# Second experts layer: part of the normalising, the row compares and the list of experts on GpSimd, choice of experts by halves

## The edit

Units 1, 3 and 7 of the eight are normalised by GpSimd, and VectorE skips them. The choice of two experts, eleven operations on all 32 tiles, is done for the first 16 tiles and then for the other 16. In the compares GpSimd makes the row compare of every odd unit, one operation for each of its eight tiles, where VectorE makes one for the whole unit. GpSimd also makes `expert_of`, in 8 compares, 3 additions and 2 more operations, ahead of the gathers. VectorE has one `memset` of a small table more, which signals that the second half's scale is there.

```diff
@@ -1704,12 +1704,22 @@
         if gated:
             gate = [sb(f"gate{n}", [P, nf, P]) for n in range(2)]
 
-        norm_ready, xhat_ready = sem("norm_ready"), sem("xhat_ready")
+        end_normed, xhat_ready, xhat_pool = sem("end_normed"), sem("xhat_ready"), sem("xhat_pool")
+        first_half = lambda u: u < UNITS // 2
+        units_by = lambda pool, end: len([u for u in range(end) if (u in BY_POOL) == pool])
+
+        def wait_xhat(eng, u):
+            if u in BY_POOL:
+                eng.wait_ge(xhat_pool, units_by(True, u + 1))
+            else:
+                eng.wait_ge(xhat_ready, units_by(False, u + 1))
+
         rows_stored = [sem(f"rows_stored{n}") for n in range(4)]
         xt_made, xt_taken = sem("xt_made"), sem("xt_taken")
         lt_made, lt_taken, logits_made = sem("lt_made"), sem("lt_taken"), sem("logits_made")
         route, counted, ranked = sem("route"), sem("counted"), sem("ranked")
         hot_made, hot_act, hot_tile, tabled, listed = (sem(n) for n in ("hot_made", "hot_act", "hot_tile", "tabled", "listed"))
+        rows_hot, rows_hot_pool, fetch = sem("rows_hot"), sem("rows_hot_pool"), sem("fetch")
         known, leaned, weighted = sem("known"), sem("leaned"), sem("weighted")
         gathered = [sem(f"gathered{n}") for n in range(GATHERS)]
         y_stored = [sem(f"y_stored{n}") for n in range(OUTS)]
@@ -1721,7 +1731,8 @@
         lt_bank, logits_bank = core.bank[2:4], core.bank[4:6]
         rank_cols = TILES * EXPERTS
         turn_bank, hid_bank, y_bank = core.bank[0:2], core.bank[2:6], core.bank[6:8]
-        CHOSEN, COUNTED, PLACED = 14, 16, 28
+        CHOSEN, COUNTED, PLACED = 25, 27, 39
+        BY_POOL = (1, 3, 7)
 
         order = []
         for b in range(FILLED):
@@ -1736,7 +1747,7 @@
             @block.sync
             def _(sp):
                 for u in range(UNITS):
-                    sp.wait_ge(xhat_ready, u + 1)
+                    wait_xhat(sp, u)
                     sp.dma_start(by_token(rows)[:, u * UNIT:(u + 1) * UNIT], xhat[u % 4][:]).then_inc(rows_stored[u % 4], DMA_INC)
                 for b in range(FILLED):
                     sp.wait_ge(y_taken, place[b] + 1)
@@ -1746,7 +1757,36 @@
 
             @block.gpsimd
             def _(pool):
+                for u in BY_POOL:
+                    if not first_half(u):
+                        pool.wait_ge(end_normed, 1)
+                    if u >= 4:
+                        pool.wait_ge(rows_stored[u % 4], DMA_INC)
+                        pool.wait_ge(xt_made, u - 3)
+                    for t in range(UNIT):
+                        at = u * UNIT + t
+                        ins = nc.gpsimd.tensor_scalar(xhat[u % 4][:, t], core.x[:, at], core.mean[:, at:at + 1],
+                                                      core.rstd[:, at:at + 1], ALU.subtract, ALU.mult)
+                    ins.then_inc(xhat_pool, 1)
                 arrived(core, pool, "route")
+                pool.wait_ge(route, PLACED)
+                for q in range(1, UNITS, 2):
+                    g = slice(8 * q, 8 * q + 8)
+                    for m in range(8 * q, 8 * q + 8):
+                        ins = nc.gpsimd.tensor_scalar(row_hot[:, m], w["route_iota"][:], split[:, 1, m:m + 1], None, ALU.is_equal)
+                    ins.then_inc(rows_hot_pool, 1)
+                for e in range(EXPERTS):
+                    ins = nc.gpsimd.tensor_scalar(passed[:, :, e], w["route_blocks"][0:1], ends[0:1, e:e + 1], None, ALU.is_ge)
+                ins.then_inc(fetch, 1)
+                left = EXPERTS
+                for n in range(3):
+                    left //= 2
+                    pool.wait_ge(fetch, n + 1)
+                    nc.gpsimd.tensor_tensor(passed[:, :, 0:left], passed[:, :, 0:left], passed[:, :, left:2 * left], ALU.add).then_inc(fetch, 1)
+                pool.wait_ge(fetch, 4)
+                nc.gpsimd.tensor_scalar(expert_f[:], passed[:, :, 0], EXPERTS - 1.0, float(first_e), ALU.min, ALU.add).then_inc(fetch, 1)
+                pool.wait_ge(fetch, 5)
+                nc.gpsimd.tensor_copy(expert_of[:], expert_f[:]).then_inc(known, 1)
                 for n in range(4):
                     pool.wait_ge(rows_stored[n], UNITS // 4 * DMA_INC)
                 pool.wait_ge(listed, 1)
@@ -1764,6 +1804,9 @@
                 for u in range(UNITS):
                     if u == UNITS // 2:
                         some_links(to_end, NORM_LINKS)
+                        nc.vector.memset(table[:], 0.0).then_inc(end_normed, 1)
+                    if u in BY_POOL:
+                        continue
                     if u >= 4:
                         dve.wait_ge(rows_stored[u % 4], DMA_INC)
                         dve.wait_ge(xt_made, u - 3)
@@ -1785,6 +1828,9 @@
                 shape = [P, TILES, EXPERTS]
                 wide = lambda v: v.unsqueeze(2).to_broadcast(shape)
                 per_expert = lambda v: v.unsqueeze(1).to_broadcast(shape)
+                half_shape = [P, TILES // 2, EXPERTS]
+                half_wide = lambda v: v.unsqueeze(2).to_broadcast(half_shape)
+                half_reverse = w["route_reverse"][:].unsqueeze(1).to_broadcast(half_shape)
                 for n2 in range(2):
                     dve.wait_ge(logits_made, UNITS // 2 * (n2 + 1))
                     made = logits_bank[n2][:].rearrange("p (t e) -> p t e", e=32)[:, :, 0:EXPERTS]
@@ -1794,14 +1840,15 @@
                             logits[:, part], made, w["moe3_rb"][:].unsqueeze(1).to_broadcast([P, TILES // 2, EXPERTS]), ALU.add))
                     else:
                         link(nc.vector.tensor_copy(logits[:, part], made))
-                for k in range(2):
-                    if k == 1:
-                        link(nc.vector.scalar_tensor_tensor(logits[:], one_hot[:, 0], MASKED, logits[:], ALU.mult, ALU.add))
-                    link(nc.vector.tensor_reduce(best[:, k], logits[:], AX, ALU.max))
-                    link(nc.vector.tensor_tensor(match[:], logits[:], wide(best[:, k]), ALU.is_equal))
-                    link(nc.vector.tensor_tensor(match[:], match[:], per_expert(w["route_reverse"][:]), ALU.mult))
-                    link(nc.vector.tensor_reduce(first[:], match[:], AX, ALU.max))
-                    link(nc.vector.tensor_tensor(one_hot[:, k], match[:], wide(first[:]), ALU.is_equal))
+                    for k in range(2):
+                        if k == 1:
+                            link(nc.vector.scalar_tensor_tensor(logits[:, part], one_hot[:, 0, part], MASKED, logits[:, part],
+                                                                ALU.mult, ALU.add))
+                        link(nc.vector.tensor_reduce(best[:, k, part], logits[:, part], AX, ALU.max))
+                        link(nc.vector.tensor_tensor(match[:, part], logits[:, part], half_wide(best[:, k, part]), ALU.is_equal))
+                        link(nc.vector.tensor_tensor(match[:, part], match[:, part], half_reverse, ALU.mult))
+                        link(nc.vector.tensor_reduce(first[:, part], match[:, part], AX, ALU.max))
+                        link(nc.vector.tensor_tensor(one_hot[:, k, part], match[:, part], half_wide(first[:, part]), ALU.is_equal))
                 nc.vector.tensor_tensor(apart[:], best[:, 1], best[:, 0], ALU.subtract).then_inc(leaned, 1)
                 link(nc.vector.tensor_tensor(chosen[:].rearrange("p (t e) -> p t e", e=EXPERTS), one_hot[:, 0], one_hot[:, 1], ALU.add))
                 assert n[0] == CHOSEN
@@ -1833,9 +1880,10 @@
                     g = slice(8 * q, 8 * q + 8)
                     nc.vector.tensor_tensor(in_block[:, g], w["route_iota"][:, 0:BLOCKS].unsqueeze(1).to_broadcast([P, 8, BLOCKS]),
                                             split[:, 0, g].unsqueeze(2).to_broadcast([P, 8, BLOCKS]), ALU.is_equal).then_inc(hot_made, 1)
-                    nc.vector.tensor_tensor(row_hot[:, g], w["route_iota"][:].unsqueeze(1).to_broadcast([P, 8, P]),
-                                            split[:, 1, g].unsqueeze(2).to_broadcast([P, 8, P]), ALU.is_equal).then_inc(hot_made, 1)
-                    dve.wait_ge(hot_made, 2 * q + 1)
+                    if q % 2 == 0:
+                        nc.vector.tensor_tensor(row_hot[:, g], w["route_iota"][:].unsqueeze(1).to_broadcast([P, 8, P]),
+                                                split[:, 1, g].unsqueeze(2).to_broadcast([P, 8, P]), ALU.is_equal).then_inc(rows_hot, 1)
+                    dve.wait_ge(hot_made, q + 1)
                     for m in range(8 * q + ACT_TILES, 8 * q + 8):
                         ins = nc.vector.tensor_scalar(block_hot[:, m, 1], in_block[:, m], m % TILES + 1.0, None, ALU.mult)
                     ins.then_inc(hot_tile, 1)
@@ -1846,12 +1894,6 @@
                 link(nc.vector.tensor_tensor(dest_f[:], dest_f[:], padding[:], ALU.add))
                 link(nc.vector.tensor_scalar(source[:], dest_f[:], SLOT_ROWS - 1.0 + PAD_TOKEN, None, ALU.add))
```

(13 more changed lines are left out.)

## The computation

```python
x = hidden_states
router_logits = jnp.einsum('bth,eh->bte', x, router_w)
topk_values, topk_indices = jax.lax.top_k(router_logits, TOP_K)   # TOP_K = 2, 8 experts
topk_weights = jax.nn.softmax(topk_values.astype(jnp.float32), axis=-1).astype(x.dtype)
h1 = jnp.einsum('bth,efh->btef', x, w1) + b1
h1 = jax.nn.gelu(h1, approximate=False)
expert_outputs = jnp.einsum('btef,ehf->bteh', h1, w2) + b2
...
mixed_output = jnp.sum(topk_expert_outputs * topk_weights[..., None], axis=2)
```

## Where the time went without the edit

| what | value |
|---|---|
| time, median of 3 runs | 1500.21 us (1497.72 to 1505.64) |
| time of the profiled execution | 1502.57 us |
| its span | 1500.8 us |
| busy share PE / DVE / ACT / POOL | 86% / 68% / 59% / 38% |
| 906.6 to 921.3 us, units normalised and logits made: DVE busy | 10.2 of 14.7 us, POOL 0 |
| 921.3 to 933.3 us, choice and places: DVE busy | 9.8 of 12.0 us, POOL 0 |
| 933.3 to 950.2 us, compares: DVE / ACT / PE busy | 16.6 / 12.3 / 10.8 of 16.9 us, POOL 0 |
| granted clock of TensorE in 906.6 to 913.0 / 913.0 to 917.0 / 917.0 to 921.3 | 0.50 / 0.61 / 1.00 |
| granted clock of TensorE in 926.6 to 933.3 / 933.3 to 950.2 us | 0.50 / 0.80 |
| 955 to 1085 us, experts: PE busy | 126.8 of 130 us, clock 0.97 |

### Its profile

One profiled execution on the slowest core, in us unless ns is written; L12 is line 12 of the kernel. 1 busy time (PEld: TensorE's weight loads), 2 busy tenths in 40 slices (PEclk: granted clock), 3 DMA queues, 4 the chain that ended last, 5 costly groups with the idle time before them and its releaser, 6 DMA issues. The chain is left out here.

```text
span 1500.8 us, 43570 instructions
## 1 busy us (share of the span) xinstructions
PE 1294.6 (86%) x17135; PEld 1100.8 (73%) x17143; DVE 1014.4 (68%) x2619; ACT 889.4 (59%) x2064; POOL 569.5 (38%) x553
## 2 busy tenths in 40 slices
PE   6999999979999997999159985799956889888994
PEld 5898999966888895877025553699935667788994
DVE  7788898764444333998867786655559888763446
ACT  4666666643444453998736652566635566625884
POOL 3443343330000001333246660476457344453662
PEclk9999999999999998999579996899987888999997
DMA  6511100029999000331000001122222111012335
GB/s 196 190 37 31 37 27 3 3 56 142 145 152 101 1 1 20 121 114 33 1 18 20 20 6 57 35 76 71 60 59 61 33 42 36 29 36 69 95 87 188
DMA packets 148825, 94.13 MB, mean 63 GB/s; under 512 B 56240, under 2 KB 136624, under 8 KB 148112
## 3 DMA queue, kind: packets, MB, share of 16 engines
q1 hardware_dynamic: 139984, 73.51, 24.1%
q0 software_dynamic: 8640, 17.84, 4.0%
HBM read 51.32 MB, written 39.99 MB: 61 GB/s over the span
## 5 line engine op out<-in xcount | busy, mean ns | idle before, releaser
L1756 POOL DMA_INDIRECT moe_x_rows<-moe_rows,moe_source x71 | 85.5, 1204 | 87.1 <-DVE moe_source L1848 51.5
L439 POOL TENSOR_TENSOR wide_probs<-wide_probs,wide_key_mask 128x512 f32<-128x512 f32 x44 | 63.7, 1467 | 120.3 <-ACT wide_probs L623 120.3
L919 POOL TENSOR_TENSOR attn_col_bd<-attn_col_t,group_mask_sb 128x1024 f32<-128x1024 f32 x32 | 60.6, 1893 | 110.0 <-ACT attn_row_t L1150 110.0
L2464 DVE TENSOR_TENSOR moe_hidden<-banks,moe_gate 128x256 f32<-128x256 f32 x103 | 43.1, 423 | 80.8 <-ACT moe_gate L2661 77.5
L889 POOL MEMSET attn_v_bd<- 128x576 f32 x2 | 1.2, 614 | 250.8 <-POOLq L168 250.8
L2273 POOL DMA_INDIRECT moe_results<-moe_y_rows,moe_until_blocks x71 | 68.8, 968 | 49.9 <-issue 29.7
L2076 POOL DMA_INDIRECT moe_rows<-moe_xhat,moe_slot x64 | 62.2, 972 | 60.2 <-DVE moe_slot L2401 41.2
L3280 ACT ACTIVATE moe_router<-banks,moe_rb_sb 128x512 f32<-128x512 f32 x64 | 41.4, 689 | 63.1 <-PE banks L3413 45.4
L2226 POOL DMA_INDIRECT moe_until_blocks<-moe_results,moe_slot x64 | 60.9, 952 | 43.5 <-POOLq L168 25.4
L2885 PE MATMUL banks<-moe_xb_t,moe_until_blocks 128*128 128x128 f32 x568 | 75.0, 275 | 0.0
L2885 PEld LDWEIGHTS banks<-moe_xb_t,moe_until_blocks 128*128 128x128 f32 x568 | 69.0, 192 | 0.0
(11 more groups left out here) (464 smaller groups left out, 4324.2 us busy)
## 6 DMA issues: line engine op xcount, KB each, us to landing
moe_rows<-route_empty_sb SPq DMA_DIRECT2D x8, 2624.0 KB, 25.2
attn_ctx<-in_ctx_t SPq DMA_DIRECT2D x48, 128.0 KB, 2.1
moe_until_blocks<-moe_rows SPq DMA_DIRECT2D x71, 66.0 KB, 1.9
moe_pack_sb<-in_moe_pack SPq DMA_DIRECT2D x8, 578.0 KB, 4.2
moe_results<-moe_y_rows SPq DMA_DIRECT2D x71, 64.0 KB, 1.5
moe_w_sb<-in_moe_w SPq DMA_DIRECT2D x2, 2048.0 KB, 7.2
moe_until_back<-moe_results SPq DMA_DIRECT2D x16, 256.0 KB, 5.7
moe_pack_sb<-in_moe_pack SPq DMA_DIRECT2D x9, 384.0 KB, 4.9
```

Of the source, the lines that this page charges most:

```text
L439: nc.gpsimd.tensor_tensor(some, some, keys, ALU.mult).then_inc(masked, 1)
L919: nc.gpsimd.tensor_tensor(col_bd[:], col_t[u.parity][:].unsqueeze(1).to_broadcast(shape), w["group_mask"][:].unsqueeze(2).to_broadcast(sha ...
L1756: nc.gpsimd.indirect_dma_start(x_rows[b % GATHERS][:], None, rows, bass.IndirectOffsetOnAxis(ap=source[:, b:b + 1], axis=0)).then_inc(gath ...
L2464: nc.vector.tensor_tensor(hidden[m % DEEP][:].rearrange("p f t -> p (f t)"), hid_bank[m % DEEP][:, hid_cols:2 * hid_cols], gate[m % DEEP][ ...
```

## Measured

New time over old: 1.0112, so slower.

| | before | changed |
|---|---|---|
| median of 10 runs | 1502.01 us (1493.44 to 1506.24) | 1518.71 us (1514.10 to 1520.49) |
| ratio | | 1.0112, 95% interval 1.0091 to 1.0134 |
| profiled execution: its own time, its span | 1502.57, 1500.8 us | 1517.26, 1515.5 us |

The changed kernel is slower by 16.8 us (1502.0 times 0.0112; 13.7 to 20.1 by the interval). The prediction said 4.6 us faster.

What follows compares the result with a forecast made beforehand. A VectorE chain, with short TensorE and ScalarE steps, was taken to bound some 46 us before the second experts layer's gathers. Choice 1.1, normalising 0.3 and row compares 3.2 sum to 4.6 us: 1495.6 us, 8 in 10 between 1491.5 and 1500.5.

Steps and rivals of the forecast that it cites:

- the stretch of compares: Row compares before the second experts layer: with four compares off VectorE, ScalarE becomes the limit and 3.2 us are saved.
- the price of a GpSimd compare: Row compares on GpSimd: 32 of 128 columns at about 0.3 us each, like its bf16 copy, 10 us in all.
- The list: List of experts on GpSimd: about 4 us, done near 947.5, before the list of sources at 949.
- The choice by halves: Choice of experts on VectorE: the first half fills idle time, about 1.1 us come off, for 2.4 us more work.
- The normalising: Normalising before the choice, paced by TensorE at its low clock: GpSimd's three units bring perhaps 0.3 us.
- The relief of VectorE and ScalarE: Row compares: VectorE needs 12.0 us, down from 16.6; ScalarE, busy 12.3 us, becomes the limit, its eighth unit ending near 946.9.
- The way to the other side: Row compares: at 0.73 us each GpSimd's 32 take 23.4 us, giving 1506.3 us; slower by over 0.5% had chance 0.08.
- The likeliest case: Whole kernel: 4.6 us saved, 1495.6 us, with GpSimd's row compares at about 0.3 us each.

## Looking back

### Why the prediction was wrong

**Main cause.** GpSimd's 32 row compares took 27.0 us, where the prediction had 10, and TensorE waited for them instead of for ScalarE: the stretch of compares went from 16.9 to 27.2 us where it was forecast to shrink to 13.7. With these compares back on VectorE and all else as changed, the kernel took 1499.8 us, ratio 0.9988 (0.9968 to 1.0008) to the kernel before; with them on GpSimd it took 1518.7, ratio 1.0112. The list of experts, which GpSimd makes after the compares, added 3.9 us to the 10.3 of that stretch, because the compares ended so late.

**The step that failed** was the price of a GpSimd compare: "about 0.3 us each, as its bf16 copy of that shape". Two things were wrong in it.

- Alone it costs 0.58 us, twice the copy's 0.29. The copy reads one tensor and nothing else; the compare also reads a value per partition and works on it; which of these makes it dearer is not shown. VectorE does the same 128 columns in 0.15 us (1.21 for eight tiles). The Trainium skill (GPSIMD Engine Reference, 4.1 Engine selection) says of elementwise work on GpSimd that "1-input is roughly line-rate". This trace doesn't bear that out for a compare of 128 columns, which takes 0.58 us against VectorE's 0.15.
- Beside VectorE's wide compares it took 1.1 and 2.2 us by turns, because it had to wait until they were over. With the places read from PSUM, so that VectorE's compares had one input in SBUF in place of two, all 32 took 0.60 us at the median, 18.65 us in all: waiting for VectorE was 8.3 of the 27.0 us. The Trainium skill (SBUF — State Buffer, Who interferes with whom) has this as a rule, that a VectorE instruction with two SBUF inputs contends with a GpSimd instruction that reads SBUF, and the runs agree.

The first part alone turns the gain of this stretch into a loss. With the places read from PSUM, no GpSimd compare took longer than 0.64 us, and the stretch still took 18.9 us where it took 16.9 with nothing moved. That kernel took 1507.4 us, ratio 1.0045 (1.0010 to 1.0079), and of the 5.5 us by which its gathers started late, 2.0 are these compares and 3.9 the list behind them, less 0.4 saved earlier.

**The list.** The prediction gave GpSimd's list of experts 4 us and had it done before the list of source tokens, which the gathers need too. This overlap failed as well: the list took 6.4 us, and as the compares ended late, it stood between them and the first gather, in the queue that also issues the gathers. With the list alone back on VectorE the first gather came 4.0 us sooner, and the kernel took 1509.5 us. In the kernel before, VectorE made this list beside the first gathers, and the prediction said that taking it away from there brings nothing. Nothing in the runs speaks against that: with all row compares on VectorE, the first gather came 46.3 us after the layer's first normalising operation with the list and three units of normalising on GpSimd, and 45.75 with both on VectorE.

**The choice by halves** was forecast at 1.1 us and brought 1.0: with it alone, the operation behind the choice started 19.1 us after the first normalising operation, where it had been 20.1. This step was right, and invisible in the time (1500.7 us, ratio 0.9988, 0.9966 to 1.0010). Its extra work was put at 2.4 us and is 2.0: 24 operations at 0.32 us are 7.7, against 5.35 us from 921.33 to 926.68 and 0.32 for the first copy in the kernel before.

**The normalising** was to bring 0.3 us and cost 0.3: that same operation came at 19.4 us with GpSimd's three units. A tile takes GpSimd 0.80 us, and TensorE started the second unit 3.55 us after the first normalising operation instead of 3.21.

**The relief of VectorE and ScalarE** came nearly as forecast. VectorE's part of the compares ended 13.2 us after its start (929.34 to 942.58), 12.0 forecast; its short bf16 operations took longer beside GpSimd. ScalarE, which scales VectorE's block compares and was to set the pace, was done 14.3 us after the start (943.62), 13.6 forecast. It bought nothing, since TensorE then waited for GpSimd.

**The way to the other side** was named with the right mechanism, a slow compare or a port shared with VectorE, and priced at 0.73 us a compare and 1506.3 us. That is 0.4% above the 1500.21 us that the prediction started from, and only 0.08 was given to anything slower by over 0.5%, where the measured 1.1% lies. The compare came to 0.84 us on average and the list to 6.4 us, and both reasons named, slow in itself and held up by VectorE, were true at once. The likeliest case rested on the one cheap row, the copy, while an addition of two tensors of 256 columns took GpSimd 0.73 us in the same trace.

The parts add up to 13.5 us: -0.7 up to the first block compare, +10.3 in the stretch of compares, +3.9 from the last table product to the first gather. That is just below what was measured, 16.8 us (13.7 to 20.1). What the rest is stays open. Between the six profiles the unchanged stages scatter more than that: 899.8 to 906.6 us ahead of this layer, 401.1 to 409.1 us behind it.

### What to carry to other kernels

Before work moves to GpSimd, price one instruction of exactly that form there, or take the dearest row that is near it, and compare with what the other engines of the same pipeline need for a unit; at 0.58 us for what VectorE does in 0.15, four units of eight took 18.65 us and could not fit where VectorE and ScalarE need 13 to 14; two would take about 9.3 with nothing in their way (an estimate, not tried). Look also at what VectorE does at that moment: while it runs operations with two inputs in SBUF, GpSimd gets little done (nine compares in 13.65 us here, the other 23 in 13.36), and one copy of 0.29 us that put one of these inputs in PSUM freed it, at a price of 1.0 us in VectorE's part. And keep work of low urgency off the queue that issues the next stage's gathers: the list of experts cost 4.0 us there.

### What the runs showed of the hardware that was not expected

- For the wide compares the wait was one-sided. VectorE's wide compares took 0.74 and 1.21 us both beside GpSimd and without it (0.75 and 1.22), while GpSimd's 0.6 us compares became 1.1 and 2.2. VectorE's short bf16 operations were held up: three of 128x72 took 0.35 us before, 0.50 to 0.53 beside GpSimd, and 0.53 and 0.71 by turns once the places were read from PSUM and GpSimd's compares ran on without a wait. So that change took the wait off GpSimd and put a smaller one on VectorE.
- How small GpSimd's instruction is doesn't help it. With VectorE running its compares without a gap, eight compares of one partition and 72 columns took 16.85 us, against 3.70 us with VectorE idle: one for each of VectorE's eight units.
- VectorE's compare takes as long with one input in PSUM as with both in SBUF (0.74 and 1.21 us).
